# Storing n as rows and loading it by DMA transposes, with another order of the first tiles

## What was changed

Five things are changed. The rounded n is stored as rows from three buffers, TensorE's transposes of it (`pe_tn`) and VectorE's copies (`dve_nT`) are gone, and a window is loaded by one DMA transpose, the first two at tiles 24 and 28. The casts of W2 go from ScalarE to GpSimd, and so do four casts of W1's second half, which VectorE did. The order of the first tiles' work in the queues of SP, ScalarE and VectorE is another. The mu units run in tiles 4 to 15 instead of 3 to 16, and the scales come one tile earlier (`SUM_AT` 17), with the convolution's first part of that tile behind them. The qu units start one tile earlier, so four instead of eight are left for the FFN, and these run at every fourth step.

```diff
-SUM_AT = 18
-QU_FROM = 19
+SUM_AT = 17
+QU_FROM = 18
...
 def mu_step(p):
-    return {3: 1, 4: 3}.get(p, 5)
+    return {4: 4, 15: 5}.get(p, 5 + p % 2)
...
+LEFT_AT = [7 + 4 * i for i in range(len(LEFT))]
...
     def sp_n(e, p):
-        e.wait_ge(v_nT, p + 1)
-        e.dma_start(out=scr_n[p + 1], in_=nT[:, (p % 2) * D:(p % 2 + 1) * D]).then_inc(d_n[p % 2], 16)
+        e.wait_ge(v_n, p + 1)
+        e.dma_start(out=scr_n[128 * (p + 1):128 * (p + 2), :],
+                    in_=nbf[:, (p % 3) * D:(p % 3 + 1) * D]).then_inc(d_n[p % 3], 16)
...
     def sp_win(e, w):
...
-        for i in range(2):
-            e.dma_start(out=nw[:, :, 8 + 128 * i:136 + 128 * i], in_=xv(scr_n[2 * w + 1 + i])).then_inc(d_nw[w % 2], 16)
-        e.dma_start(out=nw[:, :, 0:8], in_=xv(scr_n[2 * w])[:, :, 120:128]).then_inc(d_nw[w % 2], 16)
-        e.dma_start(out=nw[:, :, 264:272], in_=xv(scr_n[2 * w + 3])[:, :, 0:8]).then_inc(d_nw[w % 2], 16)
+        r0 = 128 + WIN * w - 8
+        e.dma_start_transpose(out=nw, in_=scr_n[r0:r0 + FW, :]).then_inc(d_nw[w % 2], 16)
...
     def sp(e):
...
+            if p in (24, 28):
...
+                sp_win(e, (p - 24) // 4)
...
+    def pool_w1(e, kc):
+        e.wait_ge(d_w1[1][kc], 16)
+        e.tensor_copy(W1s[:, kc * E2:(kc + 1) * E2].rearrange("p (h c) -> p h c", h=2)[:, :, 512:1024],
+                      land[KC + kc].rearrange("p (h c) -> p h c", h=2)).then_inc(p_w1, 1)
+
+    def pool_w2(e, kc):
+        e.wait_ge(d_w2[kc], 16)
+        e.tensor_copy(W2s[:, kc * D:(kc + 1) * D], land[kc]).then_inc(p_w2, 1)
...
     def pool(e):
...
         pool_rstd(e, 2)
+        for kc in range(0, KC, 2):
+            pool_w1(e, kc)
...
         for p in range(3, NT):
             pool_rstd(e, p)
+            if p in (5, 6):
+                for kc in range(4 * (p - 5), 4 * (p - 4)):
+                    pool_w2(e, kc)
...
-    def pe_tn(e, p):
-        e.wait_ge(v_n, p + 1)
-        e.wait_ge(a_xT, max(p + 1, 2))
-        if p == 1:
-            e.wait_ge(v_nT, 1)
-        for kc in range(KC):
-            i = e.transpose(bT[:, kc * 128:(kc + 1) * 128], nbf[:, kc * 128:(kc + 1) * 128], idb[:])
-        i.then_inc(t_n, 1)
...
     def act(e):
...
+        act_w1(e, 1, (5, 7))
         act_xb(e, 3)
-        act_w1(e, 1, (5, 7))
...
-            if p == 3:
-                for kc in range(KC):
-                    e.wait_ge(d_w2[kc], 16)
-                    e.activation(W2s[:, kc * D:(kc + 1) * D], land[kc], Act.Copy).then_inc(a_w2, 1)
...
-    def dve_nT(e, p):
-        e.wait_ge(t_n, p + 1)
-        if p >= 2:
-            e.wait_ge(d_n[p % 2], 16 * (p // 2))
-        e.tensor_copy(nT[:, (p % 2) * D:(p % 2 + 1) * D], bT[:]).then_inc(v_nT, 1)
```

More of the change, by code:

```diff
@@ L90, in bg_units @@
 def bg_units(p):
-    if 3 <= p < SUM_AT - 1:
-        i = sum(mu_step(t) for t in range(3, p))
+    if 4 <= p < SUM_AT - 1:
+        i = sum(mu_step(t) for t in range(4, p))
         return [("mu", u) for u in range(i, min(NU, i + mu_step(p)))]
@@ L123, in build_nc @@
     out_h = ap("out", [CORE_T, D], F32, "ExternalOutput")
-    scr_n = ap("scr_n", [NT + 1, 128, D], BF16, "Internal")
+    scr_n = ap("scr_n", [(NT + 1) * 128, D], BF16, "Internal")
     scr_r = ap("scr_r", [CORE_T, D], F32, "Internal")
@@ L155, in build_nc @@
     xnb = sa("xnb", [128, D], BF16)
-    nbf = sa("nbf", [128, D], BF16)
-    nT = sa("nT", [128, 2 * D], BF16)
+    nbf = sa("nbf", [128, 3 * D], BF16)
     sg = sa("sg", [128, 2 * 512])
@@ L167, in build_nc @@
     brow = sa("brow", [128, 512], BF16)
-    lnc = sa("lnc", [128, 2 * 24])
+    lnc = sa("lnc", [128, 4 * 24])
     ca.close()
@@ L223, in build_nc @@
     d_r = [sem("d_r0"), sem("d_r1")]
-    d_n = [sem("d_n0"), sem("d_n1")]
+    d_n = [sem("d_n0"), sem("d_n1"), sem("d_n2")]
     d_bg = [sem(f"d_stage{i}") for i in range(8 + 12)]
@@ L237, in build_nc @@
     a_w1 = sem("a_W1_cast")
-    a_w2 = sem("a_W2_cast")
     a_xb = sem("a_xn_bf16")
@@ L256, in build_nc @@
     v_w1 = sem("v_W1_cast")
+    p_w1 = sem("p_W1_cast")
+    p_w2 = sem("p_W2_cast")
     v_bn = sem("v_stats")
@@ L259, in build_nc @@
     v_n = sem("v_n_bf16")
-    v_nT = sem("v_nT")
     v_gl = [sem("v_glu0"), sem("v_glu1")]
@@ L274, in build_nc @@
     t_x = sem("t_xnT")
-    t_n = sem("t_nT")
     t_w = [sem("t_W1_set0"), sem("t_W1_set1")]
@@ L357, in sp @@
         sp_x(e, 0)
+        sp_x(e, 1)
         w1_load(e, 0, 0)
-        sp_x(e, 1)
-        w1_load(e, 0, 2)
-        w1_load(e, 0, 4)
         sp_x(e, 2)
-        w1_load(e, 0, 6)
+        for kc in range(2, KC, 2):
+            w1_load(e, 0, kc)
         for kc in range(KC):
@@ L367, in sp @@
         e.wait_ge(p_set, 4)
-        e.dma_start(out=scr_n[0], in_=zrow).then_inc(d_z, 16)
-        sp_n(e, 0)
+        e.dma_start(out=scr_n[0:128, :], in_=zrow).then_inc(d_z, 16)
         e.wait_ge(v_f, 1)
@@ L373, in sp @@
         sp_x(e, 4)
-        sp_n(e, 1)
+        sp_n(e, 0)
         for kc in range(4):
             w2_load(e, kc)
+        sp_n(e, 1)
         e.wait_ge(d_t1, 16)
@@ L395, in sp @@
                 sp_r(e, p - 4)
[L396 to L399, removed]
+            if p in (24, 28):
+                e.wait_ge(d_z, 16)
+                e.wait_ge(d_n[0], 16 * 2)
+                e.wait_ge(d_n[1], 16 * 2)
+                e.wait_ge(d_n[2], 16 * 2)
+                sp_win(e, (p - 24) // 4)
+        for i in range(3):
+            e.wait_ge(d_n[i], 16 * 11)
         sp_r(e, 29)
@@ L417, in pool_rstd @@
     def pool_rstd(e, p):
-        c = (p % 2) * 24
+        c = (p % 4) * 24
         v, y, t = lnc[:, c + 14:c + 15], lnc[:, c + 15:c + 16], lnc[:, c + 16:c + 17]
@@ L481, in pe_tx @@
         e.wait_ge(a_xb, p + 1)
-        if p == 1:
-            e.wait_ge(a_xT, 1)
-        elif p:
-            e.wait_ge(v_nT, p)
+        if p:
+            e.wait_ge(a_xT, p)
         for kc in range(KC):
@@ L488, in pe_tx @@
         i.then_inc(t_x, 1)
-    def pe_tn(e, p):
-        e.wait_ge(v_n, p + 1)
-        e.wait_ge(a_xT, max(p + 1, 2))
-        if p == 1:
-            e.wait_ge(v_nT, 1)
-        for kc in range(KC):
-            i = e.transpose(bT[:, kc * 128:(kc + 1) * 128], nbf[:, kc * 128:(kc + 1) * 128], idb[:])
-        i.then_inc(t_n, 1)
     def w1_cast_wait(e, s, kc):
         if kc % 2 == 0:
-            e.wait_ge(v_w1, 4 * s + kc // 2 + 1)
+            e.wait_ge(p_w1 if s else v_w1, kc // 2 + 1)
         else:
@@ L580, in pe_w2 @@
             if t == 0:
-                e.wait_ge(a_w2, j + 1)
+                e.wait_ge(p_w2, j + 1)
             lhs = convT[:, j * WIN + (t % 2) * 128:j * WIN + (t % 2 + 1) * 128]
@@ L590, in pe_f1 @@
         if hc == 0:
-            e.wait_ge(d_nw[w % 2], 64 * (w // 2 + 1))
+            e.wait_ge(d_nw[w % 2], 16 * (w // 2 + 1))
         if k == 0:
@@ L629, in pe @@
         pe_bias_half(e, 0, 0)
-        pe_tn(e, 0)
         pe_w1(e, 1, 0, range(0, KC))
         pe_bias_half(e, 1, 0)
-        pe_tn(e, 1)
         pe_tx(e, 2)
@@ L636, in pe @@
         pe_bias_half(e, 2, 0)
-        pe_tn(e, 2)
         pe_w1(e, 0, 1, range(0, KC))
@@ L644, in pe @@
         pe_bias_half(e, 2, 1)
-        pe_tn(e, 3)
         for p in range(3, NT):
@@ L651, in pe @@
                 pe_tx(e, p + 1)
-            if is_conv(p):
+            if is_conv(p) and p != SUM_AT:
                 pe_conv(e, p, 0)
@@ L655, in pe @@
                 e.wait_ge(v_sp, 1)
-                e.wait_ge(a_cT, 4 * ((SUM_AT - 2) // 2))
+                e.wait_ge(a_cT, 4 * ((SUM_AT - 3) // 2))
                 for k3 in range(3):
@@ L661, in pe @@
             pe_bias(e, p)
-            if nx:
-                pe_tn(e, p + 1)
+            if p == SUM_AT:
+                e.wait_ge(v_qs, 1)
+                pe_conv(e, p, 0)
             if is_conv(p):
@@ L728, in act_mu @@
         if n == 0:
-            e.wait_ge(v_w1, KC)
+            e.wait_ge(p_w1, KC // 2)
             e.wait_ge(a_w1, KC)
@@ L735, in act_mu @@
             if m == NU - KEPT + 1:
-                e.wait_ge(a_w2, KC)
+                e.wait_ge(p_w2, KC)
             if m < NU + 4:
@@ L830, in act @@
             w1_load(e, 0, kc)
+        act_w1(e, 0, (1,))
         e.wait_ge(v_fs, 1)
@@ L833, in act @@
         act_xb(e, 0)
-        act_w1(e, 0, (1,))
+        act_w1(e, 0, (3,))
         act_xT(e, 0)
-        act_w1(e, 0, (3,))
+        act_w1(e, 0, (5,))
         act_xb(e, 1)
         act_xT(e, 1)
-        act_w1(e, 0, (5, 7))
+        act_w1(e, 0, (7,))
         act_sig(e, 0, 0)
@@ L890, in act @@
                     act_bg(e, kind, u)
-            if p == 3:
-                for kc in range(KC):
-                    e.wait_ge(d_w2[kc], 16)
-                    e.activation(W2s[:, kc * D:(kc + 1) * D], land[kc], Act.Copy).then_inc(a_w2, 1)
         e.wait_ge(t_w[1], NT)
         e.wait_ge(v_gl[1], NT)
-        e.wait_ge(d_n[0], 16 * 17)
-        e.wait_ge(d_n[1], 16 * 16)
+        for i in range(3):
+            e.wait_ge(d_n[i], 16 * 11)
         for u in range(4):
@@ L905, in act @@
```

(49 more changed lines are left out.)

## The program it belongs to

```python
xn = layernorm(x)                                  # x: (4, 8192, 1024)
# branch 1: gated linear unit, depthwise convolution of 15 taps, linear
h = xn @ W1 + b1                                   # 1024 -> 2048
a, g = split(h, 2)
conv = depthwise_conv(a * sigmoid(g), softmax(conv_shared_weight))
r = conv @ W2 + b2
# branch 2: FFN with rounded activations (n) and ternary weights (q1, q2)
n = round(xn * 127 / max|xn|) / 127 * max|xn|      # per token
q1, q2 = ternary(w1), ternary(w2)                  # scale: mean of |w|
h = silu(conv3(n @ q1.T) + conv_b)                 # 1024 -> 4096, 3 taps over tokens
out = x + r + round(h) @ q2.T                      # per token scale
```

## The kernel as it stood

| what | value |
|---|---|
| time, median of 3 runs | 1493.92 us (1491.35 to 1496.22) |
| the profiled execution's own time | 1484.11 us |
| its span, slowest core | 1482.5 us (all cores 1477.5 to 1482.5) |
| TensorE busy | 1364.3 us, 92% |
| VectorE busy | 1123.9 us, 76% |
| ScalarE busy | 869.6 us, 59% |
| GpSimd busy | 437.3 us, 29% |
| chain that ended last | TensorE 58%, VectorE 20%, issue 8%, ScalarE 7%, DMA 3% |

### Profiler output for the unedited kernel

The page is one execution under the profiler, slowest core; times in us unless marked ns, Lnnn a source line. Parts: engine busy times, 40 slices in busy tenths (PEclk is TensorE's granted clock), DMA queues, the critical chain, the costliest instruction groups (busy, mean ns, idle before and its releaser), DMA issues.

```text
span 1482.5 us, 29884 instructions; the slowest of 8 cores (1477.5 to 1482.5 us)
## 1 busy us (share of the span) xinstructions
PE 1364.3 (92%) x9447; PEld 816.2 (55%) x9447; DVE 1123.9 (76%) x2029; ACT 869.6 (59%) x1256; POOL 437.3 (29%) x505
## 2 busy tenths in 40 slices
PE   3479999999999766999999999999999999999998
PEld 1134545444444444666666666666666666666653
DVE  4456676778885477788888888888888888888883
ACT  3266777478888585555555555555655555555540
POOL 4122122222220002333333433433333333324335
PEclk9789999999999989999999999999999999999999
DMA  9986899525764531221322223214213312322223
GB/s 280 180 270 224 301 310 304 183 100 176 256 238 163 147 98 16 53 63 44 72 83 48 59 72 73 59 45 100 59 44 88 73 44 61 80 63 59 55 74 86
DMA packets 121466, 177.94 MB, mean 120 GB/s; under 512 B 76452, under 2 KB 76624, under 8 KB 121312
## 3 DMA queue, kind: packets, MB, share of 16 engines
q1 hardware_dynamic: 98576, 97.13, 22.3%
q10 hardware_dynamic: 17792, 61.51, 13.1%
q0 software_dynamic: 4944, 17.39, 6.9%
HBM read 132.94 MB, written 43.07 MB: 119 GB/s over the span
## 4 chain that ended last, share of the span: by engine, by line
PE 58%; DVE 20%; issue 8%; ACT 7%; DMA 3%; DVEq 1%; ACTq 1%; SPq 1%; POOL 1%; POOLq 0%
PE bk L600 20%; PE bk L618 9%; PE bk L620 6%; PE bk L523 5%; PE bk L525 5%; DVE tapA L1080 5%; DVE mx L1099 4%; PE bT L620 3%; PE bk L583 3%; PE bk L584 3%; DVE ro L1147 2%; DVE y L1084 2%; ACT tapA L797 2%; DMA xr<-xin 2%; PE bC L565 2%
## 5 line engine op out<-in xcount | busy, mean ns | idle before, releaser
L600 PE MATMUL bk<-nTw,q 128*128 128x258 bf16 x4096 | 515.7, 276 | 34.3 <-DVE y L1084 26.6
L600 PEld LDWEIGHTS bk<-nTw,q 128*128 128x128 fp8e4 x4096 | 397.6, 98 | 155.3 <-issue 49.0
L797 ACT ACTIVATE tapA<-bk,cb_c,cw_c 128x256 f32<-128x256 f32 x512 | 282.4, 559 | 322.7 <-PE bk L600 300.8
L618 PE MATMUL bk<-q,n2T 128*128 128x512 fp8e4 x1024 | 387.6, 379 | 2.7 <-DVE n2T L1133 2.6
L1080 DVE SCALAR_TENSOR_TENSOR tapA<-bk,cw_c,tapA 128x256 f32<-128x256 f32 x512 | 245.3, 479 | 91.7 <-ACT tapA L797 87.8
L1084 DVE SCALAR_TENSOR_TENSOR y<-bk,cw_c,tapA 128x256 f32<-128x256 f32 x512 | 247.6, 484 | 63.1 <-DVE tapA L1080 22.5
L473 POOL TENSOR_TENSOR qt<-h2a,s2b 128x1024 f32<-128x1024 f32 x64 | 151.7, 2374 | 424.2 <-ACT s2b L918 217.1
L473 POOL TENSOR_TENSOR qt<-h2b,s2b 128x1024 f32<-128x1024 f32 x64 | 152.0, 2386 | 270.7 <-DVE n2T L1133 184.6
L523 PE MATMUL bk<-W1s,xnT 128*128 128x512 bf16 x512 | 197.6, 386 | 15.7 <-ACT W1s L822 13.3
L525 PE MATMUL bk<-W1s,xnT 128*128 128x512 bf16 x512 | 197.0, 385 | 0.0
L620 PE MATMUL bk<-q,n2T 128*128 128x512 fp8e4 x512 | 194.0, 379 | 0.0
(11 more groups left out here) (114 smaller groups left out, 1474.5 us busy)
## 6 DMA issues: line engine op xcount, KB each, us to landing
stg<-fw2t ACTq DMA_DIRECT2D x40, 512.0 KB, 6.7
xr<-xin SPq DMA_DIRECT2D x33, 512.0 KB, 9.3
scr_r<-rt SPq DMA_DIRECT2D x32, 512.0 KB, 4.7
ro<-scr_r SPq DMA_DIRECT2D x32, 512.0 KB, 3.5
ro<-xin POOLq DMA_DIRECT2D x32, 512.0 KB, 5.4
out<-ro SPq DMA_DIRECT2D x32, 512.0 KB, 2.9
q<-fw1t ACTq DMA_DIRECT2D x31, 512.0 KB, 9.7
q<-fw2t ACTq DMA_DIRECT2D x24, 512.0 KB, 10.0
```

The source lines that it names most:

```text
L600: i = e.matmul(bank[:, 0:258], q1[:, kc * HID + hc * 128:kc * HID + (hc + 1) * 128], nTw[:, o:o + 258], start=(kc == 0), stop=(kc == KC - 1))
L618: e.matmul(b0[:, 0:512], lhs, q2[:, hc * D:hc * D + 512], start=(hc == 0), stop=(hc == HC - 1))
L797: e.activation(tapA[:, (k % 3) * WIN:(k % 3 + 1) * WIN], bank[:, 1:1 + WIN], Act.Identity, bias=cbc[:, hc:hc + 1], scale=cwc[:, hc * 3 + 1 ...
```

## On the chip

New time over old: 0.9774, so faster.

The changed kernel took 1460.18 us in the median of 4 runs (1459.1 to 1461.95); the kernel before, beside it, 1494.39 us. The ratio is 0.9774 with a 95% interval of 0.9755 to 0.9794. The forecast was 1462 us.

What follows compares the result with a forecast made beforehand. The prediction took TensorE to bound the kernel where the change acts, between 100 and 500 us. Its terms, 16 + 9 + 7.7 + 6 - 7, about 32 us, took 1493.9 to 1462 us, range 1444 to 1484.

Steps and rivals of the forecast that it cites:

- What leaves TensorE's queue shortens the span nearly one for one, 0.55 us a tile, 16 us.: First stage, 100 to 500 us: removing the transposes of n saves 0.55 us in each of about 29 steady tiles, 16 us.
- VectorE loses its copy, but is not what ends the tile.: Steady tiles: VectorE's copy of n out of PSUM goes, but VectorE does not end the tile; no gain counted.
- Given back: the DMA engines come close to full; 7 us for waits at the weight scales.: Weight sums: 5 or 6 units in shorter tiles bring DMA engines from 0.83 close to full; 7 us lost at the scales.
- The start: 9 us of a 13.3 us wait for a cast of W1.: Start: new ScalarE order and casts on GpSimd save 9 us of TensorE's 13.3 us wait for a W1 cast.
- The window's wait of 7.7 us goes.: Border to the FFN: the first window is loaded many tiles earlier, so its wait of 7.7 us goes.
- Four units left in place of eight: 6 us.: Border to the FFN: four weight units left, spread wider, save 6 us of the 22.1 us of waits for the taps.
- The way to the other side: 16 windows' DMA transposes hold a shared queue: 4 us wait each, 64 us lost, about 1526 us; chance of slower 0.07.

## Review

### Why the prediction was right, and which of its steps failed

The change made the kernel 34.2 us faster, 1494.4 to 1460.2, ratio 0.9774. There is no single cause. The two traces show four about equal parts: 6.8 us at the start, 6.3 us net over tiles 5 to 32 (+2.6, -1.9 and -7.0), 6.6 us at the border to the FFN and 7.3 us in the FFN. The largest single cause is the storing of n as rows: alone in the old kernel it made tiles 5 to 32 15.3 us shorter, and in the changed kernel some 8 us of that were lost again where the sums of the weights are formed. The forecast of 1462 us was right because its gains and its give-back were about right in size. For its largest term that was partly luck: the 16 us for TensorE's transposes came near 15.3 only because VectorE's copy, which was put at nothing, made up for what the transposes did not cost.

- **"What leaves TensorE's queue shortens the span nearly one for one, 0.55 us a tile, 16 us."** Right where TensorE had no gap. With the row storage and its DMA transposes put alone into the old kernel, tiles 5 to 16 went from 138.1 to 132.6 us, 0.5 a tile, and TensorE was busy 100 of 100 us in both. Not right from tile 19 on: with the eight transposes a tile put back alone, these 13 tiles took 165.5 us against 163.2 to 163.7 without them. Only some 2 us of the 9 gained there at full clock come from TensorE's own instructions, and over tiles 5 to 32 some 6 of the 16.
- **"VectorE loses its copy, but is not what ends the tile."** This step failed. With the copy put back beside the transposes, with the waits on the PSUM bank that n shared with `xnT`, tiles 19 to 32 took 172.2 us, the old pace. The 6.7 us between 165.5 and 172.2 came with the copy: from 320 to 440 us TensorE then waited 2.6 us for VectorE's residual adds and 2.3 us for its gated product, where it had waited 0.3 us, and never for the bank or for n. In the old kernel it was 6.0 us, all for the adds. VectorE's busy share of 76% hid that its order of work held TensorE. The split holds for the new order of the adds. With the adds in their old place the 13 tiles took 172.6 us with both, 168.5 with the transposes alone and 164.6 with neither, so each was worth about 4 us there.
- **"Given back: the DMA engines come close to full; 7 us for waits at the weight scales."** The size was near, the place was wrong. The 0.83 that the prediction read is a mean over 130 to 300 us; from 150 to 250 us the DMA engines already stood at 0.91 to 0.98 of their time on the cores of the old kernel. At the scales nothing was lost: tiles 16 to 19 became 1.9 us shorter. The loss is spread over tiles 5 to 16, which took 140.7 us, 8 us more than with the row storage alone. Two things lie in that. On cores 4 to 7, which took 141.0 to 141.8 us, TensorE was busy nearly all the time at a granted clock of 0.94; on cores 0 to 3, at 0.99 to 1.00, it was 133.8 to 140.4 us, and in two runs on another chip, with the same code there and 0.99 to 1.00 on all cores, 137.5 and 138.9 us. So some 3 to 6 us go without a lower clock. There the weights are the likely cause, which is argued and not shown: on one core ScalarE waited 9.1 and 6.0 us for them between 150 and 255 us, with the DMA engines at 0.98 and 321 GB/s. But the row storage alone, with 5 units a tile, had the engines as full (0.98 to 1.00, 315 to 320 GB/s) and TensorE busy. An estimate: tiles 5 to 15 take 60 units of 512 KB in place of 55, and the 2.6 MB more are 8 us at 320 GB/s; yet two cores lost only 1 to 2 us. The Trainium skill, "DMA: Bandwidth & Descriptors", section "Where 436 GB/s comes from", gives about 358 GB/s as what HBM yields to one core; from 150 to 250 us the cores of the changed kernel and of that with the row storage alone show 315 to 324 GB/s.
- **"The start: 9 us of a 13.3 us wait for a cast of W1."** It measured 6.8 us. The wait for the cast of 13.3 us is gone, but other waits took much of it back: those for ScalarE's casts of x grew from 25.9 us (core 4 before) to 39.0 (core 6 after), and one of 11.5 us is new. That one hangs on a load of x: a load of 18.5 us, VectorE's statistics, ScalarE's cast and the copy queued behind that cast (core 6; start, duration, what, in brackets the wait):

```profile
70.69 18.50 DMA xr<-xin
```

```profile
89.28 0.69 DVE L975 BATCH_NORM_STATS2 lnc<-xr 128x6 f32<-128x512 f32 x1 [13.18 <-DMA xr<-xin]
...
92.12 1.06 ACT L771 ACTIVATE xnb<-xn 128x1024 bf16<-128x1024 f32 x1 [12.88 <-DVE xn L987]
...
93.09 0.58 ACT L790 ACTIVATE convT<-bC 128x512 bf16<-128x512 f32 x1
...
93.92 0.73 PE L569 MATMUL bC<-Tz,xglu 128*64 128x135 bf16 x12 [11.47 <-ACT convT L790]
```

  The row storage alone left the start at 120.0 us, so the gain belongs to the new order of the first tiles and casts; which part of it was not tried. It is known to a few us only: with the same code at the start, but for transposes put back from tile 4 on in some, runs on other chips took 111 to 120 us to the same mark.
- **"The window's wait of 7.7 us goes."** It measured 6.6 us. With the two first windows loaded behind the last tile the border took 18.9 us, against 11.4, and TensorE waited 6.7 us for the window.
- **"Four units left in place of eight: 6 us."** It measured 7.3 us. With eight left the FFN took 986.6 us, against 978.9 with four and 986.2 in the old kernel, so this is the whole of the FFN's gain. By the trace of core 4 some 4.5 us of it are waits for the taps (23.5 us with eight left, 19.0 with four), which was the term's reason, and an estimated 2.4 us a granted clock of 0.58 over 10 us of the FFN's start, which stayed at 1.00 with four; the prediction had no such term. Number and spacing of the units were changed together.
- **The way to the other side, "each DMA transpose could make TensorE wait 4 us",** did not come: the 16 took 6.0 us from issue to landing in the median, and no wait of TensorE for a window is left in the changed kernel. Loaded late, though, the first one made TensorE wait 12.3 us on one core with the row storage alone, where the plain loads had cost 7.7; loaded late in the changed kernel it was 6.5 to 8.7 us.

On the slowest core of the changed kernel the clock took a part back: from tile 19 to 32 cores 4 to 7 took 166.3 to 167.1 us, and cores 0 to 3 took 163.5 to 164.9. From 340 to 380 us core 6 had TensorE busy all the time at a granted clock of 0.93, and core 1 had 1.00:

```profile
340.00:380.00 40.00, 40.00 (x279) 18.73 (x277) 32.20 (x57) 35.77 (x42) 10.27 (x32) 0.93 0.91 275
```

What lowered it is open: on other chips, with parts of the change put back, all cores had 1.00 there, and so had those of the old kernel.

Open as well is what lies between the 27 us of the stretches and the 34.2 us of the medians, since the profiled execution of the old kernel was 10 us faster than its median. The clock may have a part in it: on another chip one execution of the old kernel took 1493.6 us with cores 4 to 7 at 0.964 to 0.973, and those of 1481.5 to 1485.8 us had 0.974 to 0.983 on all cores. The clocks of the executions behind the 1494.4 us are not on record.

### What to carry to other kernels

Removing work from the busiest engine is worth its time only while that engine has no gaps in the stretch; put the bare instructions back without their data flow, and the trace tells whether they fill gaps or push the end. Removing a detour through a shared bank also takes out the other engine's part, and here that second part was worth as much as the first with the old order of the adds and three times as much with the new one: two engines that wait for each other share a gain, and putting one part back in one order doesn't give its price in another. When tiles become shorter, whatever is streamed per tile needs more bandwidth, so a higher number of units a tile and a shorter tile together can ask more of the DMA engines than they give; that this gave the gain back here is likely, not shown.

### What the runs showed of the hardware

A DMA transpose of 272 rows by 1,024 bf16 columns landed 6.0 us after its issue in the median, and was issued from SyncE beside other loads. The row of SyncE's issues in the changed kernel (duration of the issue in ns: shortest, median, longest) and the landing times:

```profile
L335 SPq DMA_TRANSPOSE nTw<-scr_n x16: 2137/3816/6193, 370.5 to 1330.4; - x16
...
DMA to landing us min/median/max: 4.3/6.0/11.8
```

The issue alone held SyncE's queue 3.8 us in the median. That is no more than the plain loads that it replaces: in the kernel before, a window's four had issues of 0.66 (twice), 1.97 and 0.99 us in the median, 4.3 us in all. Two of them late at the border held the queue 10.8 and 16.1 us, on one core each of the two runs that loaded them late. The Trainium skill, "DMA: Bandwidth & Descriptors", section "Rules for kernel authors", wants such a transpose from SyncE or ScalarE and not as a plain DMA with a rearranged pattern; the trace here shows only the first kind, and the packets under 512 B fell from 76,452 to 45,220, with the row storage alone as well, since the windows' short rows are gone.
